# The mixer of a Mamba-and-experts block as one flat pipeline over 16 chunks, instead of a loop over four sequences

## The edit

The loop over sequences is gone. The mixer is written out over 16 chunks of 128 tokens (128 head steps), and its projections work in 8 units of 256 tokens. While the heads of a unit run, the tables `ahead_at` and `chunk_at` put the next unit's layer norm, projections, convolution, transposes and gates between its 16 head steps; only the first unit's stand ahead, in 16 steps without heads. W_in no longer stays in SBUF: pairs of 128 columns go through a ring of three buffers and are loaded anew for each unit; mup_vector is folded into the convolution's weights and, for the gates' part, into a scaled copy of W_in in DRAM. SiLU is a tanh on ScalarE and one more VectorE operation, with the factors of one half folded into other constants; the last tap of the convolution moves to ScalarE. The exponents' tiles have two PSUM banks instead of four, each with its own semaphore count. The sum of squares is a square on ScalarE and a product with one column of ones, instead of the diagonal of a 128-column product. The experts are unchanged.

```diff
--- before.py
+++ after.py
-TURNED = [0] + list(range(2, NCH))
+UNITS = 2 * BATCH
+CHUNKS = NT
+UT = 2 * P
+STEPS = 2 * NG
+TRIO = 3
+ALL_STEPS = range(-STEPS, CHUNKS * NG + NG + 3)
+CHANNEL_STEPS = {3: [0], 4: [1, 2], 5: [3, 4], 6: [5, 6], 7: [7], 8: [8], 10: [9]}
+GATE_STEPS = {11: [0], 12: [1, 2], 13: [3, 4], 14: [5, 6], 15: [7]}
+TURN_STEPS = {9: [0], 10: [1], 11: [2], 12: [3], 15: [4]}
+CONST = 25
...
+def ahead_at(n):
+    u, s = divmod(n, STEPS)
+    u += 1
+    if not 0 <= u < UNITS:
+        return []
+    names = []
+    if s == 0:
+        names += [("hT", u, 0), ("hT", u, 1)]
+    names += [("ch", u, j) for j in CHANNEL_STEPS.get(s, [])]
+    if s == 3:
+        names += [("dt", u)]
+    if s == 8:
+        names += [("cum", u)]
+    if s == 10:
+        names += [("cumT", u)]
+    names += [("turn", u, p) for p in TURN_STEPS.get(s, [])]
+    names += [("z", u, j) for j in GATE_STEPS.get(s, [])]
+    return names
...
+def chunk_at(n):
+    c, a = divmod(n, NG)
+    q = c % NQ
+    names = []
+    if a == 0 and 0 <= c < CHUNKS and q > 0:
+        names += [("inter", c, 0), ("inter", c, 1)]
+    if a == 1 and 0 < c <= CHUNKS:
+        names += [("wo", c - 1, 0), ("ss", c - 1)]
+    if a == 2 and c > 1:
+        names += [("lg", c - 2)]
+    if a == 2 and 0 < c <= CHUNKS:
+        names += [("wo", c - 1, 1)]
+    if a == 3 and 0 <= c < CHUNKS and q < NQ - 1:
+        names += [("u", c, 0), ("u", c, 1)]
+    if a == 4 and -1 <= c < CHUNKS - 1:
+        names += [("cb", c + 1)]
+    if a == 7 and c > 0:
+        names += [("h2T", c - 1)]
+    if a == 7 and 0 <= c < CHUNKS - 1 and (c + 1) % NQ > 0:
+        names += [("ex", c + 1, 0), ("ex", c + 1, 1)]
+    return names
+def works_at(n):
...
+                k = min((k for k in range(4, 8) if k not in is_open), key=lambda k: closed[k])
...
-        win = sb("win", [P, KH, PROJ])
-        hT = sb("hT", [P, KH, SEQ])
-        mupb = zs[:, :, :].rearrange("p a b -> p (a b)")[:, 8 * SEQ - PROJ:]
+        wring = [sb(f"wring{i}", [P, KH, UT]) for i in range(TRIO)]
...
+        hT = sb("hT", [P, KH, UT])
+        pre = [sb(f"pre{i}", [P, 2, UT + TAPS - 1]) for i in range(5)]
+        cv = [sb(f"cv{i}", [P, 2, UT]) for i in range(3)]
+        th = [sb(f"th{i}", [P, 2, UT]) for i in range(3)]
...
-        with nc.Fori(0, BATCH) as b:
-            with nc.Block() as block:
+                def weight_load(i):
+                    tile = weights[i]
+                    if i >= TRIO:
+                        filled(sp, weights[i - TRIO])
+                    if tile[0] == "pair":
+                        c0 = DI + CH[2 * tile[2]] * P
+                        src = w_in[:, :, c0:c0 + UT]
+                    else:
+                        src = zw_d[tile[2]]
+                    sp.dma_start(wring[i % TRIO][:, :, :], src).then_inc(w_ld[i % TRIO], 16)
...
+                def arg(n):
+                    c, a = divmod(n, NG)
+                    f = a // 4
+                    if a % 4 == 0:
+                        pe.wait_ge(rows_in[f], 64 * (c + 1))
+                    for i in range(2):
+                        j = 2 * n + i
+                        if j == 0:
+                            pe.wait_ge(s_row2, 6)
+                        if j >= 2:
+                            pe.wait_ge(s_exp, j - 1)
+                        g = (a % 4) * 2 + i
+                        nc.tensor.matmul(bank[j % 2][:, :], st[:, f, g * P:(g + 1) * P], mv[:, f, g * 512:(g + 1) * 512],
+                                         start=True, stop=True).then_inc(s_arg, 1)
...
+                        w = wring[ring_of[tile]]
+                        for k in range(KH):
+                            last = nc.tensor.matmul(t[:, side * UT:(side + 1) * UT], w[:, k, side * P:(side + 1) * P],
+                                                    hT[:, k, :], start=(k == 0), stop=(k == KH - 1))
...
+                    elif kind == "ss":
+                        pe.wait_ge(s_sq, 2 * (u + 1))
+                        for k in range(8):
+                            last = nc.tensor.matmul(t[:, 0:1], sq[:, k, :], ones[:, 0:1], start=(k == 0), stop=(k == 7))
...
+                for n in ALL_STEPS:
+                    if 0 <= n + 2 < CHUNKS * NG:
+                        arg(n + 2)
+                    if 0 <= n < CHUNKS * NG:
+                        heads(n)
+                    for name in works_at(n):
+                        work(name)
+                    if -12 <= n <= -9:
+                        mod_row(n + 14)
...
+                        nc.scalar.activation(pre[p][:, :, TAPS - 1:], t[:, :].rearrange("p (i t) -> p i t", i=2), ACT.Copy)
+                        for side in range(2):
+                            c = CH[2 * p + side]
+                            ins = nc.scalar.activation(cv[i % 3][:, side, :], t[:, side * UT:(side + 1) * UT], ACT.Identity,
+                                                       bias=cvp[:, c, TAPS:TAPS + 1], scale=cvp[:, c, TAPS - 1:TAPS])
+                        ins.then_inc(free[k], 1)
...
+                        half = ring(tile)
+                        t = filled(act, tile)
+                        nc.scalar.activation(half[:, :, :].rearrange("p i t -> p (i t)"), t[:, :], ACT.Tanh,
+                                             scale=0.5).then_inc(s_th, 1)
...
+                            nc.scalar.activation(half[:, :, :], cv[i % 3][:, :, :], ACT.Tanh, scale=0.5).then_inc(s_th, 1)
...
+                def squares(c, i):
+                    act.wait_ge(s_g, 2 * c + i + 1)
+                    if c:
+                        filled(act, ("ss", c - 1))
+                    part = slice(4 * i, 4 * i + 4)
+                    nc.scalar.activation(sq[:, part, :], yg[:, c % 2, part, :], ACT.Square).then_inc(s_sq, 1)
...
+                for m in range(-STEPS, CHUNKS * NG + NG + 5):
...
+                    for name in works_at(m - 2):
+                        if is_last(name):
+                            leave(name)
...
+                def conv(tile):
+                    i = 5 * tile[1] + tile[2]
+                    was_read(dve, tile)
+                    done = [0, 0]
+                    for tap in range(TAPS - 1):
+                        for side in range(2):
+                            c = CH[2 * tile[2] + side]
+                            if tap:
+                                dve.wait_ge(s_v, done[side])
+                            ins = nc.vector.scalar_tensor_tensor(out=cv[i % 3][:, side, :], in0=pre[tile[2]][:, side, tap:tap + UT],
+                                                                 scalar=cvp[:, c, tap:tap + 1], in1=cv[i % 3][:, side, :],
+                                                                 op0=ALU.mult, op1=ALU.add)
+                            if tap < TAPS - 2:
+                                done[side] = tick(ins)
+                            else:
+                                ins.then_inc(s_conv, 1)
...
+                def silu(tile):
+                    u, p = tile[1], tile[2]
+                    i, at = 5 * u + p, tanh_at[tile]
+                    dve.wait_ge(s_th, at + 1)
+                    now = cv[i % 3][:, :, :]
+                    nc.vector.scalar_tensor_tensor(out=now if p else BC[u % 2][:, :, :], in0=th[at % TRIO][:, :, :], scalar=1.0,
+                                                   in1=now, op0=ALU.add, op1=ALU.mult).then_inc(s_silu, 1)
+                def silu_z(tile):
+                    u, p = tile[1], tile[2]
+                    at = tanh_at[tile]
+                    dve.wait_ge(s_th, at + 1)
+                    t = filled(dve, tile)
+                    reads(tile, nc.vector.scalar_tensor_tensor(
+                        out=zs[u % 2][:, 2 * p:2 * p + 2, :].rearrange("p i t -> p (i t)"),
+                        in0=th[at % TRIO][:, :, :].rearrange("p i t -> p (i t)"), scalar=1.0, in1=t[:, :], op0=ALU.add,
+                        op1=ALU.mult))
...
+                for n in range(-STEPS, CHUNKS * NG + NG + 4):
+                    c, a = divmod(n, NG)
+                    u, s = divmod(n, STEPS)
+                    if 0 <= n < CHUNKS * NG:
+                        dve.wait_ge(s_exp, 2 * n + 2)
+                        heads = M[n % 3][:, :].rearrange("p (h t) -> p h t", t=P)
+                        nc.vector.tensor_tensor(heads, heads, cbm[c % 2][:, :].rearrange("p (o t) -> p o t", o=1)
+                                                .broadcast_to([P, GRP, P]), ALU.mult).then_inc(s_m, 1)
+                    for name in works_at(n - 1):
+                        leave(name)
+                    for tile in closes(n - 2):
+                        if tile[0] == "zpair":
+                            silu_z(tile)
+                    for tile in closes(n - 2):
+                        if tile[0] == "pair":
+                            conv(tile)
...
+                    if a == 3 and 0 < c <= CHUNKS:
+                        residual_sum(c - 1)
...
```

(64 more changed lines are left out.)

1637 lines of the change are left out of this document (842 added, 795 removed).

## What the kernel has to compute

```python
mod = (_silu(c) @ wmod).reshape(4, 6, 1, -1)          # sa, ca, ga, sb, cb, gb
h = _layernorm(x) * (1 + ca) + sa                     # x: (4, 512, 512)
# mixer
proj = h @ W_in * mup_vector                          # (4, 512, 2368)
z, xBC, dt = jnp.split(proj, [1024, 2304], axis=-1)
xp = jnp.pad(xBC, ((0, 0), (3, 0), (0, 0)))
xBC = silu(conv_b + sum(conv_w[:, k] * xp[:, k:k + 512] for k in range(4)))
dt = softplus(dt + dt_bias); dA = exp(-exp(A_log) * dt)
# for each token: state = state * dA + (dt * x) B ;  y = state C + D * x
g = y * silu(z)
g = g * rsqrt(mean(g ** 2) + 1e-5) * norm_w
x = x + ga * (g @ W_out)
h2 = _layernorm(x) * (1 + cb) + sb
# experts: logits = h2 @ gate_w.T + gate_b, top 4 of 32, softmax of the four,
# each expert: down((up + 1) * gate * sigmoid(1.702 * gate)), weighted sum
x = x + gb * experts(h2)
```

## Where the time went without the edit

| what | value |
|---|---|
| median of 3 runs | 1546.89 us (1543.98 to 1550.07) |
| the profiled execution's own time | 1545.86 us |
| its span | 1544.1 us, mean granted TensorE clock 0.877 |
| TensorE matmul busy | 1325.4 us (86%), 6230 instructions |
| VectorE busy | 859.6 us (56%), 1413 instructions |
| ScalarE busy | 457.2 us (30%), 900 instructions |
| GpSimd busy | 479.4 us (31%), 371 instructions |
| busy, 210 to 260 us, in the first sequence's chunks | TensorE 41.79 us, VectorE 37.65 us, clock 0.83 |
| busy, 1040 to 1540 us, the experts | TensorE 453.83 us, VectorE 245.35 us, clock 0.96 |

### Its profile

One profiled execution on the slowest core, in us unless ns is written; L12 is line 12 of the kernel. 1 busy time (PEld: TensorE's weight loads), 2 busy tenths in 40 slices (PEclk: granted clock), 3 DMA queues, 4 the chain that ended last, 5 costly groups with the idle time before them and its releaser, 6 DMA issues. The chain is left out here.

```text
span 1544.1 us, 19459 instructions
## 1 busy us (share of the span) xinstructions
PE 1325.4 (86%) x6230; PEld 715.3 (46%) x6230; DVE 859.6 (56%) x1413; ACT 457.2 (30%) x900; POOL 479.4 (31%) x371
## 2 busy tenths in 40 slices
PE   5689889798989798888889895499999999999960
PEld 1444556344556344455445562345455455455430
DVE  1865665375676365773666664734444444444437
ACT  0136322145222254331363221222222222222210
POOL 4102442102541012531024421224444444444430
PEclk9699877898888898878997788599999999999985
DMA  9010100100000100010100003797789798875548
GB/s 378 30 55 1 33 24 21 63 8 10 25 23 28 62 2 11 32 35 14 56 10 24 24 21 136 286 365 198 208 250 363 211 345 266 243 199 92 97 80 325
DMA packets 64231, 179.73 MB, mean 116 GB/s; under 512 B 14724, under 2 KB 14980, under 8 KB 58884
## 3 DMA queue, kind: packets, MB, share of 16 engines
q1 hardware_dynamic: 39992, 117.79, 21.0%
q0 software_dynamic: 18848, 46.02, 14.0%
q10 hardware_dynamic: 5296, 14.63, 2.4%
HBM read 134.05 MB, written 44.37 MB: 116 GB/s over the span
## 5 line engine op out<-in xcount | busy, mean ns | idle before, releaser
L1467 PE MATMUL bank<-wr,xT 128*128 x672 | 304.1, 596 | 0.2 <-issue 0.2
L1425 POOL DMA_INDIRECT acc_d<-yo,idx x82 | 130.1, 1587 | 241.9 <-DVE yo L1556 238.4
L1467 PEld LDWEIGHTS bank<-wr,xT 128*128 128x128 f32 x672 | 128.5, 192 | 160.6 <-issue 160.6
L1534 DVE TENSOR_TENSOR gu<-bank,br 128x512 f32<-128x512 f32 x84 | 58.1, 691 | 219.2 <-PE bank L1467 219.2
L1483 PE MATMUL bank<-wr,at 128*128 x328 | 154.4, 593 | 0.0
L1007 DVE TENSOR_TENSOR pre<-pre,cbm 128x1024 f32<-128x1024 f32 x88 | 144.4, 1655 | 6.3 <-ACT pre L788 6.3
L595 PE MATMUL bank<-hT,win 128*128 128x512 f32 x320 | 147.3, 609 | 0.0
L788 ACT ACTIVATE pre<-bank 128x512 f32<-128x512 f32 x176 | 94.8, 600 | 147.5 <-PE bank L631 147.3
L1516 ACT ACTIVATE at<-bank 128x256 f32<-128x256 f32 x83 | 31.8, 383 | 337.4 <-PE bank L1474 337.4
L696 PE MATMUL bank<-wout,yg 128*128 128x512 f32 x256 | 112.9, 594 | 0.0
L1418 POOL DMA_INDIRECT xg<-h_d,idx x88 | 87.3, 992 | 66.7 <-issue 52.5
(11 more groups left out here) (243 smaller groups left out, 1913.0 us busy)
## 6 DMA issues: line engine op xcount, KB each, us to landing
wr<-in_wexp SPq DMA_DIRECT2D x32, 1536.0 KB, 9.5
br<-in_bexp SPq DMA_DIRECT2D x32, 512.0 KB, 10.2
acc_d<-zero SPq DMA_DIRECT2D x2, 4352.0 KB, 18.9
x_in<-in_x SPq DMA_DIRECT2D x5, 1024.0 KB, 5.3
win<-in_w_in ACTq DMA_DIRECT2D x1, 4736.0 KB, 31.3
x_t<-in_x SPq DMA_DIRECT2D x16, 256.0 KB, 2.7
x_d<-x_t SPq DMA_DIRECT2D x16, 256.0 KB, 2.0
h_d<-h SPq DMA_DIRECT2D x16, 256.0 KB, 2.0
```

Of the source, the lines that this page charges most:

```text
L1425: pool.indirect_dma_start(acc_d[s % 2], rows(s), yo[s % 4][:, :], None, compute_op=ALU.add).then_inc(scattered[s % 2], 16)
L1467: product = nc.tensor.matmul(GUB[c][:, :], xT[c][:, k * P:(k + 1) * P], part(wr, rings[u + LAG], k * 2 * FF, 2 * FF), start=(k == 0), stop ...
```

## A guess before measuring

TensorE and VectorE, evenly loaded, bound the mixer: start near 90 us, 128 steps 768 us, drain 25 us, ending near 883 instead of about 950 us. With the experts unchanged, about 70 us less gives 1476 us, range 1420 to 1535 us.

## On the chip

Change in run time: -10.0%.

The kernel after takes 1392.86 us (1389.41 to 1397.39), the kernel before, beside it, 1548.48 us (1543.98 to 1552.67): a ratio of 0.8997 with a 95% interval of 0.8958 to 0.9036. That is about 155 us less, where 70 us were predicted.

A forecast was written before the change was run, and what follows sets the result against it.

The forecast's parts named there:

- the clock is a cost of its own: In the mixer, about a sixth was taken as a lower clock, which denser work would bring near full.
- The work of TensorE per head step, projections included: In the mixer, TensorE would need about 5.2 us per head step if the clock came near full.
- eight products of 256 columns: In the projections, they should take as much as four of 512 columns, about 3.45 us, or a little more.
- the load of VectorE: In the mixer, about 150 us per sequence plus some 14 us for SiLU products, about 5.1 us per head step.
- the loss between the engines: In the head steps, evenly loaded TensorE and VectorE would not overlap fully, so a step takes 6.0 us.
- 6.0 us for all 128 head steps: In the mixer's head stretch, every step was taken at 6.0 us, 768 us in all.
- The start: Ahead of the first heads: they would come near 90 us instead of 144 us, without W_in loaded and scaled whole.
- the drain: At the mixer's end, behind the last heads: 25 us.
- the base: The end of the mixer in the kernel before, taken as about 950 us.
- The expert stage: Behind the mixer: the experts would keep their time.
- The rival with tighter queues: In the mixer, two exponent banks couple engines tighter, clock near 0.8, step 6.7 us, about 1570 us; chance of slower 0.06.

## Afterwards

### Why the prediction was too small

**Main cause: the projections stand between the heads.** The kernel went from 1548.5 to 1392.9 us. With the same instructions, but each unit's projections in a block of their own instead of between the head steps, it took 1543.2 us, no different from the kernel before (1544.7 us beside it, ratio 0.9992, 0.9979 to 1.0004). In the kernel before, once per chunk TensorE's transposes for the router wait some 2 us for the norm's output, which VectorE starts and GpSimd ends (16 waits, 28.2 us), and TensorE has nothing else to do. Behind such a wait it runs at half clock for some 7 to 14 us. Between the heads the projections fill these waits, and the heads fill the waits that the projections have for the convolution and its SiLU. In the comparison of the mixed and the unmixed kernel, 82.6 us of the 155.3 us are idle time of TensorE and 72.7 us are the same 6550 records run at a lower clock (0.86 against 0.96 from the first to the last heads). The last 16 head steps, which have no projections beside them in either, take 57.2 and 57.3 us; a unit with projections takes 91.6 us mixed and 112.8 us unmixed. The 150 us are the worth of mixing against this unmixed kernel. Part of them is a price of its block of 256 tokens: 46.6 us of waits stand inside it, mostly for the SiLU product behind the convolution, and the kernel before has no such wait in its block of 512. Taken off as an estimate, they leave some 100 us.

**That the clock is a cost of its own was right, and is shown.** The prediction took a sixth of the mixer to be a lower clock. With two useless products put into each wait of the kernel before, ahead of the router's transposes, it took 1503.2 instead of 1544.7 us, though it had some 30 us more to compute (16 times 1.9 us); the logits' products behind the wait fell from 1.92 to 1.08 us. So useless work in one wait per chunk gained 40 us, where the change gained 155. In slices of 4 us the granted clock is 0.50 or 1.00, or between them where it changes inside a slice (0.72); these two levels are 1.2 and 2.4 GHz. The Trainium skill, "TensorE: Matmul & The Clock Gate", section "What's actually happening", describes it so: throttled is the default, and activity releases it. The traces agree: with the projections apart, the clock is 0.50 behind a wait of 3.14 us and comes back to 1.00 while TensorE is busy.

**The work of TensorE per head step, projections included: right.** 5.2 us were predicted; busy for 585.5 us in the 112 steps that have projections beside them makes 5.23 us. That eight products of 256 columns cost about as much as four of 512 was right too: they take 3.62 to 3.72 us, and the four took 3.60 us.

**The first step that failed: the load of VectorE, and with it the loss between the engines.** The prediction gave VectorE 5.1 us per head step, almost as much as TensorE, and added 0.8 us per step because two evenly loaded engines would not overlap, which made 6.0 us. In the same 112 steps VectorE is busy for 487.9 us, 4.36 us per step, and TensorE waits for 41.5 us, 0.37 us per step, so a step takes 5.60 us. That is 45 us of the miss. No row of the kernel before gives the 150 us per sequence behind the 5.1 us: three full turns of its loop have VectorE busy for 128.4, 131.0 and 129.3 us. That the loss was smaller because VectorE was less loaded is argued; no run shows it.

**The second step that failed: 6.0 us for all 128 head steps.** The projections of the first unit stand ahead of the first heads, in the 90 us of the start, so the last 16 head steps have none beside them. They were charged for them all the same, 96 us, and take 57.2 us, 3.57 us per step. That is another 39 us. Together the 128 steps take 684 instead of 768 us.

**The start was right, the drain and the base were not quite.** The first heads were expected near 90 us and come at 92.3 us (144.0 before). The drain took 35.3 us from the last heads to the first product of the experts, where 25 us were taken, and the mixer of the kernel before ended at 962.6 us, where 950 us were taken. These two differences nearly cancel (10 us one way, 13 the other), which is luck: so the 84 us of the head steps come out as about the whole miss (1476 predicted, 1392.9 measured). The expert stage kept its 581 us, as forecast. The direction was right; the 155 us saved are more than twice the 70 us that were forecast.

The earlier start is not a gain that stands alone: with the projections apart the first heads come at 97.4 us, and the kernel still takes as long as the kernel before, since its stretch from the first to the last heads is 835 us against 769 us. Those 769 us hold the projections of three sequences, the 835 us those of three and a half: half a sequence's projections were moved from the start into the stretch.

**What the prediction left out: the worth of tanh.** With SiLU's own function in place of tanh, and all else as in the kernel after, ScalarE loads a table 120 times more, at 1.28 us each, and the kernel takes 1468.8 us: 76 us, half of the gain, is lost. The Trainium skill, "ScalarE: Activation LUTs", section "Table sets: the hidden batching unit", lists tanh in the set of exp; the trace agrees, since the kernel after has no table load from the first to the last heads. The same page, section "What ACT_TABLE_LOAD costs", gives 2.66 us for each switch with its drain; here the next activation starts 1.29 us behind the start of the load, and the one before ends 0.02 us ahead of it, so the measured 1.3 us decides.

**The rival with tighter queues did not happen in the mixed kernel.** It was feared that two banks for the exponents would couple the engines more tightly and a step would take 6.7 us. (By its own terms, 100 us, 128 steps and the drain, that makes about 1580 us and not 1570.) In the kernel after TensorE waits for the exponentials for 8.4 us in all ahead of the exponents' products. With the projections apart these waits are 30.7 us, and 3.9 us in the kernel before, which has four banks. At least one of them, of 3.14 us, comes from the square that now stands ahead of the exponentials on ScalarE; what the two banks cost there is not shown.

Not tried is the separate worth of the smaller parts: weights streamed for each unit, the sum of squares by one column, the last tap on ScalarE, and the loop's turns, of which three hold TensorE for 25.8 us in all in the kernel before and which no later kernel has. In the kernel with the projections apart they come to nothing net, together with the earlier start and against the waits of its block; what each would be worth in the mixed kernel stays open. Nor was the half-clock share taken out of the unmixed kernel alone, so 72.7 us is read from busy times at equal instructions and not from a run of its own.

### What to carry to other kernels

A wait of TensorE costs more than its length when it lets the clock fall: look behind each wait of a few microseconds (2.25 and 3.14 us here) for the same instruction at two durations, and count that time too. Put independent work beside the stage whose partner engine sets the pace, and look first for what stands in the way, such as a ScalarE function that needs another table. Work that is moved ahead of a pipeline is missing at its end: count the last turns without it. Take an engine's load for a forecast from the whole stage, since the loss between two engines was sized here by a load that no row gave.

### What the runs showed of the hardware

In the kernel before the clock fell behind a wait of 2.25 us, with head steps around it that leave TensorE partly idle; in the kernel after a wait of 1.92 us between projections left it at 1.00. Where it fell, TensorE was fully busy for some 8 to 14 us before the clock came back.

A product of two SBUF operands on VectorE (128x1024, float32) took 1.22 us with GpSimd idle and 2.09 us on average (6.28 us for three) beside GpSimd's operations. The Trainium skill, "SBUF — State Buffer", section "Who interferes with whom", states that a VectorE instruction with two inputs in SBUF contends with a GpSimd instruction that reads SBUF; the traces agree in kind.

The product of the squares with one column of ones takes 1.84 us for eight tiles, against 2.05 us for the 128 columns of before. Its 16 weight loads, which overlap, fill nearly all of that time (1.75 us for 15 records), so with so few columns it is the weight loads that are paid for.
